# Turned rows kept in DRAM for the shared expert, and the routed and late shared stages joined in one block

**Profiler page.** One profiled execution on the slowest core, in us unless ns is written; L12 is line 12 of the kernel. 1 busy time (PEld: TensorE's weight loads), 2 busy tenths in 40 slices (PEclk: granted clock), 3 DMA queues, 4 the chain that ended last, 5 costly groups with the idle time before them and its releaser, 6 DMA issues. The chain is left out here.

```text
span 1448.3 us, 31682 instructions
## 1 busy us (share of the span) xinstructions
PE 1310.5 (90%) x10043; PEld 1106.8 (76%) x10044; DVE 702.2 (48%) x1504; ACT 721.1 (50%) x1290; POOL 721.6 (50%) x570
## 2 busy tenths in 40 slices
PE   4798989999999999959799699999999999969997
PEld 2686878888888887848587588888888877858886
DVE  3577776666676666645365422222122212216666
ACT  2575767777777777654355233333333333313332
POOL 1222635363636353551468486657565854225664
PEclk8899999999999999969999899999999999989999
DMA  6700110211102020052354553555453544223443
GB/s 212 248 2 2 33 64 24 73 36 58 64 30 90 4 94 0 29 138 73 106 166 160 202 167 132 179 172 179 151 174 130 188 137 167 73 88 104 146 144 116
DMA packets 97055, 157.69 MB, mean 109 GB/s; under 512 B 7512, under 2 KB 75096, under 8 KB 96864
## 3 DMA queue, kind: packets, MB, share of 16 engines
q1 hardware_dynamic: 61584, 98.91, 20.6%
q0 software_dynamic: 11008, 33.57, 7.2%
q10 hardware_dynamic: 24400, 24.39, 5.3%
HBM read 103.85 MB, written 52.99 MB: 108 GB/s over the span
## 5 line engine op out<-in xcount | busy, mean ns | idle before, releaser
L1849 POOL TENSOR_TENSOR w_hi<-raw,nought 128x1024 fp32r<-128x1024 f32 x62 | 117.3, 1892 | 153.4 <-DMA raw<-in_rw 142.4
L711 POOL TENSOR_SCALAR_AFFINE_SELECT A<-A 128x1536 f32<-128x1536 f32 x64 | 102.7, 1604 | 146.8 <-ACT A L643 146.7
L1989 DVE TENSOR_TENSOR r_prod<-r_U,r_act_g 128x512 f32<-128x512 f32 x84 | 58.1, 692 | 233.9 <-ACT r_act_g L1947 233.9
L1904 PE MATMUL r_D<-w_down,LG 128*128 x672 | 159.1, 380 | 1.5 <-ACT LG L1961 1.5
L1947 ACT ACTIVATE r_act_g<-r_G 128x512 f32<-128x512 f32 x84 | 50.2, 597 | 213.6 <-PE r_U L91 213.6
L1851 POOL TENSOR_TENSOR w_lo<-raw,w_hi 128x1024 fp32r<-128x1024 f32 x62 | 147.5, 2379 | 4.9
L1904 PEld LDWEIGHTS r_D<-w_down,LG 128*128 128x128 f32 x672 | 121.1, 190 | 15.1 <-issue 2.1
L1284 POOL DMA_INDIRECT slot_rows<-f_sw_raw,slot_i x64 | 69.1, 1080 | 67.9 <-DVE slot_i L1397 35.2
L691 POOL TENSOR_TENSOR qz<-qT,k_sums 128x512 f32<-128x512 f32 x33 | 43.2, 1310 | 106.4 <-DVE k_sums L772 106.4
L1983 DVE TENSOR_TENSOR x_lo<-r_X,x_hi 128x256 fp32r<-128x256 f32 x84 | 35.6, 425 | 121.9 <-ACT x_hi L1938 121.9
L643 ACT ACTIVATE A<-pS 128x1536 f32<-128x1536 f32 x64 | 92.2, 1440 | 0.0
(11 more groups left out here) (277 smaller groups left out, 3843.9 us busy)
## 6 DMA issues: line engine op xcount, KB each, us to landing
raw<-in_rw SPq DMA_DIRECT2D x64, 512.0 KB, 5.4
w_down<-in_rw SPq DMA_DIRECT2D x32, 512.0 KB, 3.8
slot_rows<-X SPq DMA_DIRECT2D x24, 512.0 KB, 6.3
r_rows<-slot_rows ACTq DMA_DIRECT2D x44, 256.0 KB, 2.9
slot_results<-LG ACTq DMA_DIRECT2D x42, 256.0 KB, 2.9
X<-in_x SPq DMA_DIRECT2D x8, 1024.0 KB, 12.2
f_sw_raw<-h_rows POOLq DMA_DIRECT2D x16, 512.0 KB, 4.5
out<-s_res SPq DMA_DIRECT2D x16, 512.0 KB, 3.2
```

The lines of the kernel that those rows point to most:

```text
L711: pool.affine_select(out=a, in_=a, compare_op=ALU.is_ge, fill=0.0, base=0, pattern=[[0, 12], [1, P]], channel_multiplier=-1).then_inc(s["s ...
L1849: pool.tensor_tensor(w_hi[:, slot, w], raw[k][:, w], nought[:, :].broadcast_to([P, W3]), ALU.add).then_inc(w_lead, 1)
L1904: mm = pe.matmul(pD[:, 0:E], aT[k % 2][:, j, :], w_down[:, bass.ds(slot, 1), j * E:(j + 1) * E].rearrange("p a w -> p (a w)"), start=j == ...
```

**Starting point.**

| what | us |
|---|---|
| median of three runs | 1450.98 |
| the profiled execution | 1449.86 |
| its span in the profile | 1448.3 |
| TensorE busy in the span | 1310.5 |
| attention, to the start of the next block | 0 to 618 |
| `shared_first` | 618 to 817.5 |
| `routed`, to its last matmul | 817.5 to 1281.5 |
| first gate matmul of `shared_last` | 1292.85 |
| from there to the end | 155 |
| TensorE busy between 623 and 690 (67 us) | 54.7 |
| TensorE busy between 690 and 808 (118 us) | 105.2 |
| TensorE busy between 1372 and 1448 (76 us) | 66.4 |

**Task.**

```python
h = _layernorm(x) * (1 + ca) + sa
x = x + ga * attention(h, W_qkv, W_out)          # linear attention, 16 heads of 16
h = _layernorm(x) * (1 + cb) + sb
# ffn:
shared_out = (silu(h @ gw) * (h @ uw)) @ dw
logits = h @ gate_w
topk_ids, scores = argmax(logits), sigmoid(max(logits))
xs = h * scores                                   # sorted by expert
d = (silu(xs_e @ g_e) * (xs_e @ u_e)) @ d_e       # each token by its own expert
x = x + gb * (shared_out + routed_out)
```

**Patch.** The turned rows h2T, which `attention` already makes on chip for the logits, are now also stored to a second DRAM tensor `h2_cols` (7 of the 8 sequences there, the last one in `shared_first`). The shared expert loads them from there (`cols`), and the transposes of its groups are gone. The split of a group's rows (`rows_lead`, `rows_rest`) now stands in the middle of the group ahead of it, before that group's chunk 2. The blocks `routed` and `shared_last` are one block, `experts`: the late buffers lie over those of the routed weights, and the first two gate/up chunks of the late part are issued on TensorE among the last routed tile's steps. In `shared_first` some small work is placed elsewhere: VectorE makes the first two chunks of `sw_lo` in place of GpSimd, `by_expert` is written in its memory order and read with a stride, and `tile_slots` is one group earlier.

```diff
@@ attention
+    hT_d = nc.dram_tensor("h2_cols", [P, EC, N], F32).ap()
-    h2T = sb("h2T", [P, 2, EC, P])
+    h2T = sb("h2T", [P, EC, 2 * P])
...
+                if not first and not last:
+                    for u in range(PB):
+                        wait(sp, "h2T_out", pairs(b - 1, u))
+                        sp.dma_start(hT_d[:, :, bass.ds(((b - 1) * TB + 2 * u) * P, 2 * P)],
+                                     h2T[:, :, :]).then_inc(h2T_stored, 16)
...
+                        stored = (b - 1) * (16 * PB) + 16 * (i - 4)
+                        if not isinstance(stored, int) or stored > 0:
+                            act.wait_ge(h2T_stored, stored)
@@ shared_first
-                wait(sp, "turned", k - 1)
-                sp.dma_start(rows[k % 2][:, :, :], h2_t[:, k * G:(k + 1) * G, :]).then_inc(rows_in[k % 2], 16)
+                wait(sp, "hs_lo", k - 1)
+                sp.dma_start(cols[k % 2][:, :, :], hT_d[:, :, k * G * P:(k + 1) * G * P]).then_inc(cols_in[k % 2], 16)
...
-                for t in range(G):
-                    for c in range(EC):
-                        mm = pe.transpose(pT[:, c, t * P:t * P + P], rows[k % 2][:, t, c * P:c * P + P], ident[:, :])
-                mm.then_inc(s["turned"], 1)
...
-                act.activation(h_hi[k % 2][:, :, :], pT[:, :, :], ACT.Copy).then_inc(s["hs_hi"], 1)
+                act.activation(h_hi[k % 2][:, :, :], cols[k % 2][:, :, :], ACT.Copy).then_inc(s["hs_hi"], 1)
...
-                act.activation(by_expert[n][:, :].rearrange("p (x t) -> p t x", x=X), onehot[:, lo:hi, :], ACT.Copy).then_inc(s["split_out"], 1)
+                act.activation(by_expert[n][:, :].rearrange("p (x t) -> p x t", x=X), onehot[:, lo:hi, :].rearrange("p t x -> p x t"),
+                               ACT.Copy).then_inc(s["split_out"], 1)
...
             for k in range(1, NG + 1):
-                if k < NG:
-                    rows_lead(k)
                 silu(k - 1, 3)
...
+                    if k < NG - 1:
+                        rows_lead(k + 1)
                     silu(k, 2)
...
+            for j in range(2):
+                wait(dve, "gu_hi", j + 1)
+                dve.tensor_tensor(gu_all(sw_lo, j), gu_all(sw_raw, j), gu_all(sw_hi, j), ALU.subtract).then_inc(s["gu_lo"], 1)
@@ experts (routed and shared_last before)
+    late_cols, got = [over(raw[0], n, G * P) for n in range(2)], [over(raw[1], n, E) for n in range(2)]
...
+                    if last and k < 2:
+                        late_gate_up(0, 0, k)
+                if last:
+                    wait(pe, "y_out", it * U)
             rounds(pe, body)
+            batches(pe, late_body)
...
+            last_used = pool.value_load(rounds_i[0:1, 0:1], min_val=SURE - 1, max_val=STEPS - 1)
+            for h in range(U // 2):
+                pool.wait_ge(y_stored[h], last_used * 16 + 16)
...
+                    if not last:
+                        chunk(b, n, 1)
+                    if not first or n:
+                        combine(*behind)
+                    if not last:
+                        if not (final and n):
+                            rest_rows(b + n, 1 - n)
+                        chunk(b, n, 2)
+                        combine_early(b, n)
```

More of the change, by code:

```diff
@@ L520, in logits @@
                     for c in range(EC):
-                        mm = pe.matmul(pO[:, t * X:(t + 1) * X], h2T[:, t, c, :], gate[:, c, :], start=c == 0, stop=c == EC - 1)
+                        mm = pe.matmul(pO[:, t * X:(t + 1) * X], h2T[:, c, t * P:(t + 1) * P], gate[:, c, :], start=c == 0, stop=c == EC - 1)
                 mm.then_inc(s["lg_done"], 1)
@@ L908, in shared_first @@
     sw_raw = sb("sw_raw", [P, WEL])
-    rows = [sb(f"rows{n}", [P, G, E]) for n in range(2)]
+    cols = [sb(f"cols{n}", [P, EC, G * P]) for n in range(2)]
     h_hi = [sb(f"h_hi{n}", [P, EC, G * P], F32R) for n in range(2)]
@@ L1049, in logits @@
                     for c in range(EC):
-                        mm = pe.matmul(pT[:, 1, t * X:(t + 1) * X], h2T[u % 2][:, t, c, :], gate[:, c, :], start=c == 0, stop=c == EC - 1)
+                        mm = pe.matmul(pT[:, 1, t * X:(t + 1) * X], h2T[u % 2][:, c, t * P:(t + 1) * P], gate[:, c, :], start=c == 0, stop=c == EC - 1)
                 mm.then_inc(s["lg_done"], 1)
@@ L1490, in shared_last @@
     b0 = HB
[L1492 to L1536, removed]
-            body(b, False, False)
-        body(HB, False, True)
@@ L1735, in routed @@
-def routed(nc, scope, g):
-    ident, expert_i, third_i, start_i, rounds_i = (g[n] for n in ("ident", "expert_i", "third_i", "start_i", "rounds_i"))
-    xs_t, ys_t, rw_d = g["xs_t"], g["ys_t"], g["rw_d"]
     U = ROUND
@@ L1777, in wait, with late_wait, groups, batches @@
             eng.wait_ge(s[name], value)
-    def experts(eng, step, start=0):
+    def late_wait(eng, name, value):
+        if not isinstance(value, int) or value > 0:
+            eng.wait_ge(late[name], value)
+    def groups(b, n, per=1):
+        return b * (2 * per) + (n + 1) * per
+    def batches(eng, body):
+        body(0, True, False)
+        with eng.Fori(1, HB - 1) as b:
+            body(b, False, False)
+        body(HB - 1, False, False)
+        body(HB, False, True)
+    def each_expert(eng, step, start=0):
         for e in range(start, SLOTS):
@@ L1825, in load, with late_store, late_load, late_body @@
                 sp.dma_start(w_down[:, slot, :], w[:, 2 * W3:3 * W3]).then_inc(down_landed[slot], 16)
-            experts(sp, load)
+            def late_store(b, n):
+                sp.wait_ge(early_done, groups(b, n))
+                sp.dma_start(out_t[:, bass.ds(b * TB + n * G, G), :], res[0][:, :, :]).then_inc(stored[0], 16)
+                sp.wait_ge(y_done, groups(b, n))
+                sp.dma_start(out_t[:, bass.ds((b + b0) * TB + n * G, G), :], res[1][:, :, :]).then_inc(stored[1], 16)
+            def late_load(b, n):
+                late_wait(sp, "hs_lo", groups(b, n - 2))
+                sp.dma_start(late_cols[n][:, :, :], hT_d[:, :, bass.ds(((b + b0) * TB + n * G) * P, G * P)]).then_inc(late_cols_in[n], 16)
+            def late_body(b, first=False, final=False):
+                late_load(b, 1)
+                if not first:
+                    late_store(b - 1, 1)
+                if not final:
+                    late_load(b + 1, 0)
+                late_store(b, 0)
+            each_expert(sp, load)
+            sp.wait_ge(w_ready, 2 * X)
+            late_load(0, 0)
+            late_body(0, first=True)
+            with sp.Fori(1, HB - 1) as b:
+                late_body(b)
+            late_body(HB - 1, final=True)
+            late_store(HB - 1, 1)
+            for n in range(2):
+                sp.wait_ge(stored[n], 16 * NG)
             for n in range(SLOTS):
@@ L1853, in split, with group @@
                 pool.sem_inc(down_in, 1)
+            def group(b, n):
+                for m, used in ((0, early_gated), (1, late["y_out"])):
+                    if not isinstance(b, int) or b or n:
+                        pool.wait_ge(used, groups(b, n - 1))
+                        apart(pool, noted, b)
+                    for t in range(G):
+                        T = (b + m * HB) * TB + n * G + t
+                        pool.tensor_copy(where[m * G + t][:, :], slot_i[:, bass.ds(T, 1)]).then_inc(late["where_set"], 1)
+                        pool.wait_ge(late["where_set"], groups(b, n - 1, 2 * G) + (m * G + t + 1))
+                        apart(pool, noted, b)
+                        pool.indirect_dma_start(out=got[m][:, t, :], out_offset=None, in_=ys_d,
+                                                in_offset=bass.IndirectOffsetOnAxis(ap=where[m * G + t][:, 0:1], axis=0)).then_inc(got_in[m], 16)
             pool.memset(nought[:, :], 0.0).then_inc(nought_set, 1)
@@ L1859, in _ @@
             pool.wait_ge(w_ready, 2)
-            experts(pool, split, 1)
+            each_expert(pool, split, 1)
+            last_used = pool.value_load(rounds_i[0:1, 0:1], min_val=SURE - 1, max_val=STEPS - 1)
+            for h in range(U // 2):
+                pool.wait_ge(y_stored[h], last_used * 16 + 16)
+                apart(pool, noted, last_used)
+            for n in range(2):
+                group(0, n)
+            with pool.Fori(1, HB) as b:
+                for n in range(2):
+                    group(b, n)
         @block.tensor
@@ L1906, in down, with late_gate_up, late_down, late_body @@
                 mm.then_inc(s["down_done"], 1)
+            def late_gate_up(b, n, j):
+                k = j % 2
+                late_wait(pe, "hs_lo", groups(b, n))
+                late_wait(pe, "mul_done", groups(b, n - 1, IC) + j - 1)
+                for m, out in ((0, pG[k]), (1, pU[k])):
+                    for c in range(EC):
+                        mm = mm3(pe, out[:, :], (gu(sw_hi, m, c, j), gu(sw_lo, m, c, j)), (h_hi[n % 2][:, c, :], h_lo[n % 2][:, c, :]),
+                                 c == 0, c == EC - 1)
```

(73 more changed lines are left out.)

314 lines of the change are left out of this document (104 added, 210 removed).

**Predicted.** The prediction took TensorE to set the shared expert's pace, VectorE close behind, with two barriers costing TensorE several microseconds each. Late 15 us plus early 12 us made 27 us, giving 1424 us, between 1415 and 1437 us.

**Effect.** Faster: a run takes 2.3% less time than it did.

The changed kernel takes 1419.49 us in the median of four runs (1416.67 to 1420.21), against 1450.99 us (1450.01 to 1451.66) for the kernel before: 31.5 us less, a ratio of 0.9774 with a 95% interval of 0.9762 to 0.9786. The profiled execution took 1420.21 us, its span is 1418.6 us.

What follows compares the result with a forecast made beforehand.

Steps and rivals of the forecast that it cites:

- The barrier then falls to GpSimd, whose scatters move forward only by what their start gains, about 9 us: Early part's end: GpSimd's scatters, running until 809.8 us, hold the barrier; 12 us gained in place of TensorE's 16 us.
- VectorE's tail of 3 us: Early part, behind GpSimd's scatters: VectorE's remaining work goes, 3 us of the 12 us forecast there.
- The first turning and the first weight split go (2 us): Early part, on TensorE: the first group's transposes and first weight split disappear, 2 us of 16 us.
- The 8.46 us copy shrinks (5 us): Early part: the copy that holds ScalarE's first Silu gets shorter, 5 us of the 16 us on TensorE.
- Half of the 6.40 us wait goes, since the split no longer stands behind a scaling: Early part: half of the 6.40 us wait for h_lo goes, as the split leaves a scaling that waits for rows.
- Turning goes in the other groups (6 us): Early part: transposes disappear from the groups after the first, 6 us of the 16 us on TensorE.
- Together I put this at 15.6 us: Late part's opening: the gap after the last routed matmul goes and two gate/up chunks fill the last tile's tail, 15.6 us.
- minus 3 us: Late part: gathers still wait for the last routed store, so VectorE's first combine comes too late once, costing 3 us.
- I get 17.75 us, which is worth only 2.5 us over seven groups: Steady late groups: the period falls from 18.25 to 17.75 us, limited by a nearly full VectorE, worth 2.5 us.
- The stores in attention fit between copies 16 us apart and cost nothing: Attention: the new stores fit between copies 16 us apart, at no cost.
- The strongest way to the other side: Stores delay ScalarE's attention copies 1 us in 28 pairs, late groups slow to 18.5 us: 1454 us; chance of slower 0.04.

**Why the prediction was right, and where it was not.**

The prediction said 1424 us (1415 to 1437), faster, by 15 us in the late part and 12 us in the early part. The kernel takes 1419.5 us. The direction and the total came out, but how near the total came is in part luck: the two parts came out the other way round, 22.5 us early (10.5 us more than forecast) and 9.8 us late (5.2 us less), and the two misses partly cancel.

**The main cause of the outcome.** The largest part of the gain, 22.5 us where the whole span shrank by 29.7 us, is the block that runs the first half of the shared expert and scatters rows to their experts. Three engines hold each other up there. ScalarE works in order and does the Silus, the split and the scaling of rows. GpSimd scatters what is scaled and then loads the next rows into the buffer, and ScalarE's next scaling waits for that load. TensorE waits for the splits that stand behind that scaling, and ScalarE's next Silu waits for TensorE. The first scatter now comes 13.0 us sooner, and GpSimd waits 7.6 us instead of 15.4 us for ScalarE. Three pieces of the change were undone one at a time, and each cost the block several microseconds, where the block varied by 1.5 us in three versions that left its steps alone: the memory order of one ScalarE copy 4.7 us, the place of the split 6.9 us, and the work of turning, put back on TensorE, 5.1 us. Two smaller pieces are read from the traces and were not run by themselves. The first gate matmul starts 9.3 us into the block instead of 12.1 us, with no first turning and with the first two weight splits on VectorE. And the five small VectorE instructions that stood behind the block's last addition are done earlier, which takes 1.3 us off the way to the next block. The second part of the gain is the join of the routed and the late stage in one block: with two blocks again this stretch took 630.6 us, against 620.9 us changed and 630.7 us before. That version also loaded and split the first late rows behind the barrier, so the 9.7 us are the worth of all of this together.

**"The barrier then falls to GpSimd, whose scatters move forward only by what their start gains, about 9 us": this step failed.** The start gained 13.0 us, and the scatters themselves became shorter by 8.4 us, which the sum did not have at all, though the waits of GpSimd for ScalarE, 15.4 us in all, stood in the trace of before. The prediction took the scatters for a chain with a fixed length. They are a ring with ScalarE: with the split of a group's rows put back ahead of the group, behind a scaling that waits, the first scatter came at the same place in the block, but from the first to the last it was 110.5 us instead of 103.6 us. The block also does not end with the scatters: the last one starts 6.7 us before the next block, and VectorE's addition behind TensorE's last down chunk comes last. "VectorE's tail of 3 us" was mis-sized: behind the last scatter 1.1 us went.

**"The first turning and the first weight split go (2 us)".** Near: the first gate matmul starts 2.8 us earlier in the block.

**"The 8.46 us copy shrinks (5 us)".** Right: it takes 3.33 us, and with its old order put back the block is 4.7 us longer. One side of it is still strided, now the read. The Trainium skill, page "SBUF — State Buffer", section "Door 1: The DMA port swizzle", says that accesses which cross to a new 16-byte line pay a penalty; by that rule both orders pay on one side. The trace has no copy of this size that is in order on both sides, so how much of the 3.33 us the strided read costs is not shown; what the trace adds is that the strided write is the dearer one, 8.46 us against 3.33 us.

**"Half of the 6.40 us wait goes, since the split no longer stands behind a scaling".** Right in kind, too small. In the changed kernel this wait is gone, and TensorE's longest one at that place is 3.38 us, for another tile. With only the split put back to where it stood, TensorE's wait was 8.97 us and the block 6.9 us longer; the wait's effect on the following scatters had been left out of the sum.

**"Turning goes in the other groups (6 us)".** Near, for the early part: with 8 transposes a group put back it was 5.1 us longer. The time of the whole kernel rose by only 1.2 us, because TensorE stood 1.87 us instead of 4.58 us ahead of the last routed gate matmuls in that version, and its routed and late stretch was 3.1 us shorter.

**"Together I put this at 15.6 us" (the gap between the parts gone, and two chunks in the tail) and "minus 3 us" for the late gathers: this term was mis-sized.** From the end of the last down chunk ahead of the last routed gate matmuls to the first sum of shared and routed rows it was 48.7 us and is 41.9 us: 6.8 us where the two terms made 12.6 us. TensorE now stands 4.58 us there instead of 1.80 us, and then runs at the lower clock: the granted clock is 0.66 from 1250 to 1260 us, part of it at the 1.2 GHz level; before, in the matching stretch from 1270 to 1280 us, it was 1.00. The version with 8 extra transposes in each shared group, whose stand was 1.87 us, had its first sum after 37.8 us, 4.1 us sooner than the changed kernel, although the extra work lies in that stretch too; its granted clock was 0.83 from 1250 to 1260 us. The wait for gathered rows is real (4.61 us on VectorE, 3.52 us on TensorE), but with VectorE's first combine moved behind a chunk of the next group the stretch took 621.4 us against 620.9 us, so moving it did not help.

**"I get 17.75 us, which is worth only 2.5 us over seven groups".** The arithmetic of this step does not hold. Its start, 18.25 us, is one interval; the mean of five was 18.10 us. Less 0.87 us of turning and with two waits of 0.5 us that makes 18.2 to 18.4 us and not 17.75 us, and 0.5 us over seven groups is 3.5 us and not 2.5 us. The mean period after is 17.33 us. The weight loads of the down chunks do wait 0.47 us twice in a group for VectorE, but TensorE's matmuls are busy for 86.0 of 86.6 us in five periods, so the waits hardly reach them. VectorE was not nearly full either: it was busy for 61.9 of 90.5 us before. From the first to the last sum it is 121.4 us instead of 123.8 us, 2.4 us, because the first interval, with the gathers, is 19.6 us long. The term came out by luck.

**"The stores in attention fit between copies 16 us apart and cost nothing".** Right: 451.9 us from the first to the last copy before and 451.7 us after. Attention is 2.6 us longer in this profile, but all of that arose before the first store, and a version with the same attention, at the same granted clock of 0.88, had its next block start at 618.0 us, as before the change (618.1 us).

The strongest way to the other side, ScalarE held back by those stores and late groups at 18.5 us, did not come about in either of its parts. Its price was also added up too low: 28 us for the stores and seven groups at 0.75 us over the forecast period make 1457 us, not 1454 us.

**What to carry to other kernels.**

Where an engine that works in order has both work of the main path and work for a side chain, look for every instruction that waits for the side chain and ask what stands behind it: moving a 1 us split ahead of such a wait was worth 6.9 us of its block here, more than the turning that it belonged to (5.1 us). A side chain that waits for the main path in turn has no fixed length, so any microsecond taken from either can shorten it. When one version's time hardly moves, cut the span at the block starts before concluding: with extra transposes put in, 5.1 us of cost in one block and 3.1 us of gain in the rest left 1.9 us of the span and 1.2 us of the median. And count in the trace what an inserted piece of code became: 64 small matmuls written in the source ran as 128.

**What the runs showed of the hardware.**

- Ahead of the last routed gate matmuls, where the program jumps over the unused rounds, TensorE stood for one of two lengths: 1.80 us before and 1.87 us with 8 extra transposes a group, 4.58 to 4.89 us in the six others. The profile shows nothing that it waits for. During the stand the instruction queue (q8) lands one transfer of 0.02 MB in all of them, whether it is short or long. The Trainium skill, page "Runtime: NRT & Kernel Launch", section "Instruction fetch mechanics", says that code is fetched in 16 KiB blocks of 256 instructions and that a taken branch out of the blocks at hand stalls for a fetch. The size in the trace agrees with such a block. A version with 256 instructions more ahead of the jump stood 4.89 us; by that page this is one whole block, which would leave the code behind the jump at its old place within a block, while the 128 instructions of the extra transposes would not. No run here shows what picks the length.
- A float32 matmul written once in the source ran as two matmuls and two weight loads: 64 and 64 in the trace for 32 small ones in the source, and 8 for the 4 of a routed down product. Transposes of 128 by 128 ran as one each (64 for 64).
- Behind the stand of 4.58 us the matmuls of 512 columns were 0.63 us long and began 0.43 us apart (the 1.2 GHz level) up to about 1258 us, and from 1260.7 us they were 0.40 us long and 0.23 us apart. Twelve of them at the lower level are about 2.4 us more (12 times 0.20 us). Before the change, behind 1.80 us, they were 0.40 us long at once; but in the version whose stand was 1.87 us they were 0.63 us long too, up to 1258 us. So two stands of nearly the same length were followed by different levels of the clock.
- The granted clock of the first 160 us, where all versions but the one before run the same program, was from 0.87 to 0.94 in the profiles, and the block behind attention started from 616.7 to 620.7 us. The two versions at 0.94 started first (616.7 and 617.1 us), but at 0.88 the starts were 618.0, 620.3, 620.6 and 620.7 us, so this clock does not account for all of it.
